# Graph network with a Mamba block: convolution folded into TensorE, B replicated by DMA, norm centred on TensorE, gate and softplus correction on GpSimd

### Which function is being tuned?

```python
def _mamba(h, ...):                       # D_INNER 256, D_STATE 16, D_CONV 4
    xz = h @ w_in
    xc, z = xz[:, :D_INNER], xz[:, D_INNER:]
    xpad = jnp.pad(xc, ((D_CONV - 1, 0), (0, 0)))
    u = jax.nn.silu(sum(xpad[k:k + L] * conv_w[:, k] for k in range(D_CONV)) + conv_b)
    dbc = u @ w_xp
    dt = jax.nn.softplus(dbc[:, :DT_RANK] @ w_dt + b_dt)
    B = dbc[:, DT_RANK:DT_RANK + D_STATE]
    C = dbc[:, DT_RANK + D_STATE:]
    dA = jnp.exp(dt[:, :, None] * A[None])
    dBu = dt[:, :, None] * B[:, None, :] * u[:, :, None]
    # scan over the rows: hst = dAt * hst + dBut ; y = hst @ Ct
    y = (ys + u * D_skip) * jax.nn.silu(z)
    return y @ w_out

# layer 0: x = x + relu(adj @ (item_feat @ W_item.T + b_item) + h @ W_user.T + b_user),  h = relu(layernorm(x))
# layer 1: x = x + mamba(layernorm_affine(relu(adj @ relu(layernorm(x)) @ gcn_w + gcn_b)))
```

### What does the change do?

The convolution is folded into the input projection: the weights of each tap are multiplied by the projection's once, and TensorE sums four shifted products (24 matmuls in place of 6) from a normed chunk that keeps three columns of the last one. B's rows go to DRAM and come back replicated over the partitions by DMA, two states at a time in three buffers, in place of a matmul for each state. The drive has one buffer in PSUM in place of two in SBUF. The gate's projection moves from step 7 to step 12. TensorE centres the norm with a matrix (identity less mean), and GpSimd takes the product with the gate and the softplus correction, in halves. The additions of GpSimd no longer wait for the following scan.

```diff
-        xc = place("layer1", "xc", [P, HALF, CW + TAPS - 1])
         decay = [pair(f"decay{k}") for k in range(2)]
-        drive = [pair(f"drive{k}") for k in range(2)]
...
-        b_all = [bank(f"b_all{i}") for i in range(2)]
+        drive = ctx.enter_context(nc.psum_tensor("drive", [P, HALF, CW], F32))
...
-            def add_up(c, m, nxt, par):
+            def add_up(c, m, par, f):
 
                 if c is None:
                     return
                 pool.wait_ge(weighed, c * NS + (m + 1))
-                if m + 1 < NS:
-                    pool.wait_ge(scanned, c * NS + (m + 2))
-                elif nxt is not None:
-                    pool.wait_ge(scanned, nxt * NS + 1)
+                if f is not None and m in LAST_FRONT:
+                    pool.wait_ge(front_dve, dve_at(f, LAST_FRONT[m]))
                 if m == 0:
                     pool.wait_ge(front_act, act_at(c, "skip1"))
                 else:
@@ -465,6 +473,27 @@
                 y = ysum[par][:, :, 0:w]
                 nc.gpsimd.tensor_tensor(y, y, weighted[m % 2][:, :, 0:w], ALU.add).then_inc(summed, 1)
 
+            def behind_drive(s, n):
+
+                if s is not None:
+                    pool.wait_ge(drive_ready, s * NS + n + 2)
+
+            def gate_half(t, h, s, n, par):
+
+                behind_drive(s, n)
+                pool.wait_ge(summed, (t + 1) * NS)
+                pool.wait_ge(front_act, act_at(t, "gate1"))
+                w = width(t)
+                y = ysum[par][:, h, 0:w]
+                nc.gpsimd.tensor_tensor(y, y, gate[par][:, h, 0:w], ALU.mult).then_inc(gated, 1)
+
+            def lost_half(f, h, s, n):
+
+                behind_drive(s, n)
+                pool.wait_ge(front_act, act_at(f, "w_less_1"))
+                w = width(f)
+                nc.gpsimd.tensor_tensor(ta[:, h, 0:w], tb[:, h, 0:w], ta[:, h, 0:w], ALU.subtract).then_inc(lost_ready, 1)
...
+                    if t is not None and n in (1, 2):
+                        gate_half(t, n - 1, s, n, par)
+                    if f is not None and n in (13, 14):
+                        lost_half(f, n - 13, s, n)
...
+            def store_b(c):
+
+                act.wait_ge(front_act, act_at(c, "b_rows"))
+                if c >= 2:
+                    act.wait_ge(drive_ready, (c - 1) * NS)
+                w = width(c)
+                nc.scalar.dma_start(b_dram[c % 2, :, 0:w], rest_s[32:32 + NS, 0:w]).then_inc(b_stored, 16)
+
+            def load_b(c, m):
+
+                if c is None:
+                    return
+                k = (c * NS + m) // 2
+                act.wait_ge(b_stored, (c + 1) * 16)
+                if k >= BSLOTS:
+                    act.wait_ge(drive_ready, 2 * (k - BSLOTS + 1))
+                w = width(c)
+                nc.scalar.dma_start(b_rep[:, k % BSLOTS, :, 0:w],
+                                    b_dram[c % 2, None, m:m + 2, 0:w].broadcast_to([P, 2, w])
+                                    ).then_inc(b_in[k % BSLOTS], 16)
...
-                        act.wait_ge(front_dve, dve_at(f, "centre"))
-                        nc.scalar.activation(g_s[:, 0:w], h_s[:, 0:w], ACT.Square).then_inc(front_act, 1)
+                        act.wait_ge(front_pe, pe_at(f, "centre"))
+                        nc.scalar.activation(g_s[:, 0:w], misc[1][:, 0:w], ACT.Square).then_inc(front_act, 1)
...
+                        for part in (norm_hi, norm_lo):
+                            if f >= 1:
+                                nc.scalar.activation(part[:, 0:PAST], part[:, CW:CW + PAST],
+                                                     ACT.Copy).then_inc(front_act, 1)
+                            else:
+                                nc.scalar.activation(part[:, 0:PAST], ident[:, 0:PAST], ACT.Copy,
+                                                     scale=0.0).then_inc(front_act, 1)
+                        act.wait_ge(front_act, act_at(f, "tail_lo"))
+                        nc.scalar.activation(norm_hi[:, PAST:PAST + w], h_s[:, 0:w], ACT.Copy).then_inc(front_act, 1)
...
+                        nc.scalar.activation(tb[:, :, 0:w], tb[:, :, 0:w], ACT.Copy, bias=-1.0).then_inc(front_act, 1)
+                    if n == 13:
+                        for h in range(HALF):
+                            act.wait_ge(front_pe, pe_at(f, f"z{h}"))
+                            if f >= 2:
+                                act.wait_ge(gated, 2 * (f - 1))
+                            nc.scalar.activation(gate[par][:, h, 0:w], misc[h][:, 0:w], ACT.Silu).then_inc(front_act, 1)
+                        nc.scalar.preload_act_table_set(EXP_LN)
...
-                dve.wait_ge(b_spread, c * NS + (m + 1))
+                k = (c * NS + m) // 2
+                dve.wait_ge(b_in[k % BSLOTS], (k // BSLOTS + 1) * 16)
                 if m == 0:
                     dve.wait_ge(front_dve, dve_at(c, "dtu"))
-
-                if m >= 2 or c >= 1:
-                    dve.wait_ge(scanned, c * NS + (m - 1))
-                w = width(c)
-                nc.vector.tensor_tensor(drive[m % 2][:, :, 0:w], dtu[par][:, :, 0:w],
-                                        b_all[m % 2][:, None, 0:w].broadcast_to([P, HALF, w]),
+                if c == 0 and m == 0:
+                    dve.wait_ge(item_kept, NC)
+
+                if m >= 1 or c >= 1:
+                    dve.wait_ge(scanned, c * NS + m)
+                w = width(c)
+                nc.vector.tensor_tensor(drive[:, :, 0:w], dtu[par][:, :, 0:w],
+                                        b_rep[:, k % BSLOTS, m % 2:m % 2 + 1, 0:w].broadcast_to([P, HALF, w]),
                                         ALU.mult).then_inc(drive_ready, 1)
...
-                    if t is not None and n == 2:
-                        w = width(t)
-                        dve.wait_ge(summed, (t + 1) * NS)
-                        y = ysum[par][:, :, 0:w]
-                        nc.vector.tensor_tensor(y, y, gate[par][:, :, 0:w], ALU.mult).then_inc(gated, 1)
...
-                        dve.wait_ge(front_pe, pe_at(f, "mean"))
-                        nc.vector.tensor_tensor(h_s[:, 0:w], h_s[:, 0:w], misc[1][:, 0:w],
-                                                ALU.subtract).then_inc(front_dve, 1)
                     if n == 4:
                         dve.wait_ge(front_act, act_at(f, "rstd"))
...
-                    if n == 7:
-
-                        dve.wait_ge(front_act, act_at(f, "tap1"))
-                        for k in range(TAPS - 1):
-                            for h in range(HALF):
-                                j = k * HALF + h
-                                if j >= HALF:
-                                    dve.wait_ge(front_dve, dve_at(f, f"conv{j - HALF}"))
-                                nc.vector.scalar_tensor_tensor(
-                                    out=u[par][:, h, 0:w], in0=xc[:, h, k:k + w], scalar=conv_w_c[:, h, k:k + 1],
-                                    in1=u[par][:, h, 0:w], op0=ALU.mult, op1=ALU.add).then_inc(front_dve, 1)
-
-                        dve.wait_ge(front_dve, dve_at(f, "conv5"))
-                        nc.vector.tensor_copy(xc[:, :, 0:TAPS - 1], xc[:, :, w:w + TAPS - 1]).then_inc(conv_tail, 1)
...
-                    if n == 12:
-
-                        dve.wait_ge(front_act, act_at(f, "one_e"))
-                        nc.vector.scalar_tensor_tensor(out=ta[:, :, 0:w], in0=tb[:, :, 0:w], scalar=1.0,
-                                                       in1=ta[:, :, 0:w], op0=ALU.subtract,
-                                                       op1=ALU.subtract).then_inc(front_dve, 1)
...
+            def three(o, hi_w, lo_w, first, last, past, w):
+
+                hi, lo = norm_hi[:, past:past + w], norm_lo[:, past:past + w]
+                nc.tensor.matmul(o, lo_w, hi, start=first, stop=False)
+                nc.tensor.matmul(o, hi_w, lo, start=False, stop=False)
+                return nc.tensor.matmul(o, hi_w, hi, start=False, stop=last)
+
+            def conv_product(h, w):
+
+                cols = slice(h * P, (h + 1) * P)
+                for k in range(TAPS):
+                    ins = three(misc[h][:, 0:w], w_conv_hi[:, k, cols], w_conv_lo[:, k, cols], k == 0, k == TAPS - 1, k, w)
+                return ins
+
+            def gate_product(h, w):
+
+                cols = slice(h * P, (h + 1) * P)
+                return three(misc[h][:, 0:w], w_z_hi[:, cols], w_z_lo[:, cols], True, True, PAST, w)
+
+            def spread_c(c, m, par):
+
+                if m >= 2 or c >= 1:
+                    pe.wait_ge(weighed, c * NS + (m - 1))
+                if m == 0:
+                    pe.wait_ge(front_dve, dve_at(c, "bc_low"))
+                    if c == 0:
+                        pe.wait_ge(pick_ready, 1)
+                w = width(c)
+                nc.tensor.matmul(c_all[m % 2][:, 0:w], pick[:, m, :], parts[par][:, 0:w], start=True,
+                                 stop=True).then_inc(c_spread, 1)
...
```

(115 more changed lines are left out.)

87 lines of the change are left out of this document (37 added, 50 removed).

### What does the profiler show before the change?

How to read it: one execution, slowest core, us unless ns; L and a number is a source line. 1 busy time by engine, 2 the same in 40 slices (tenths; PEclk the granted TensorE clock), 3 DMA queues, 4 the chain that set the end, 5 groups by cost and what they waited for, 6 DMA issues and landing times. The chain is left out here.

```text
span 3065.2 us, 29041 instructions
## 1 busy us (share of the span) xinstructions
PE 2849.3 (93%) x9873; PEld 1727.6 (56%) x9873; DVE 2747.1 (90%) x2605; ACT 1789.9 (58%) x2427; POOL 812.3 (27%) x374
## 2 busy tenths in 40 slices
PE   8999999999999999999999999999999999999742
PEld 7888888888888884444444444444444444444421
DVE  7888888888888871399999999999999999999998
ACT  6888888888888870355444444444444544445542
POOL 5100000000000002044444444444444444444444
PEclk9999999999999999999999999999999999999855
DMA  9999999999999999776666667666666766675400
GB/s 340 360 365 377 373 365 378 371 368 378 372 367 378 365 327 325 264 243 235 223 232 231 226 233 243 227 231 225 234 231 236 234 229 223 234 240 195 117 7 7
DMA packets 207432, 828.31 MB, mean 270 GB/s; under 512 B 19186, under 2 KB 79524, under 8 KB 206772
## 3 DMA queue, kind: packets, MB, share of 16 engines
q1 hardware_dynamic: 206612, 825.81, 75.3%
q0 software_dynamic: 672, 0.65, 0.1%
HBM read 816.14 MB, written 10.24 MB: 270 GB/s over the span
## 5 line engine op out<-in xcount | busy, mean ns | idle before, releaser
L1048 PE MATMUL acc<-adjb,node_h 128*128 128x512 f32 (+1 forms) x3120 | 1378.5, 590 | 0.0
L466 POOL TENSOR_TENSOR ysum<-ysum,weighted 128x1024 f32<-128x1024 f32 (+1 forms) x320 | 741.8, 2318 | 1148.7 <-DVE hist L869 1104.1
L804 DVE TENSOR_TENSOR adj_lo<-adjb,adj_hi 128x1536 fp32r<-128x1536 f32 (+1 forms) x520 | 888.5, 1728 | 165.8 <-ACT adj_hi L544 161.3
L1048 PEld LDWEIGHTS acc<-adjb,node_h 128*128 128x128 f32 x3120 | 599.9, 193 | 649.7 <-issue 624.4
L544 ACT ACTIVATE adj_hi<-adjb 128x1536 fp32r<-128x1536 f32 (+1 forms) x520 | 745.6, 1452 | 167.5 <-DMA adjb<-in_adj_main 82.3
L869 DVE TENSOR_TENSOR_SCAN hist<-decay,state,drive 128x512 f32<-128x512 f32 (+1 forms) x640 | 793.2, 1278 | 1.8 <-issue 0.4
L602 ACT ACTIVATE decay<-dt,Aneg_c 128x512 f32<-128x512 f32 (+1 forms) x640 | 419.5, 703 | 331.4 <-DVE hist L869 328.0
L1039 PE MATMUL acc<-adj_hi,item_lo 128*128 128x512 f32 (+1 forms) x1560 | 607.8, 390 | 4.7 <-DVE adj_lo L804 4.2
L1040 PE MATMUL acc<-adj_lo,item_hi 128*128 128x512 f32 (+1 forms) x1560 | 599.9, 385 | 0.0
L1041 PE MATMUL acc<-adj_hi,item_hi 128*128 128x512 f32 (+1 forms) x1560 | 599.9, 385 | 0.0
L884 DVE TENSOR_TENSOR weighted<-hist,c_all 128x1024 f32<-128x1024 f32 (+1 forms) x320 | 378.7, 1183 | 5.7 <-PE c_all L1103 5.6
(11 more groups left out here) (128 smaller groups left out, 1703.9 us busy)
## 6 DMA issues: line engine op xcount, KB each, us to landing
adjb<-in_adj_main SPq DMA_DIRECT2D x988, 768.0 KB, 5.8
adjb<-in_adj_last SPq DMA_DIRECT2D x52, 408.0 KB, 4.2
x_in<-in_x SPq DMA_DIRECT2D x19, 256.0 KB, 6.7
x_dram<-x_s SPq DMA_DIRECT2D x19, 256.0 KB, 6.7
x_in<-x_dram SPq DMA_DIRECT2D x19, 256.0 KB, 4.8
out_rows<-x_in SPq DMA_DIRECT2D x19, 256.0 KB, 5.2
node_h<-in_featT SPq DMA_DIRECT2D x3, 1280.0 KB, 9.2
adjr<-in_adj_rest SPq DMA_DIRECT2D x38, 32.0 KB, 5.4
```

The costliest lines, as they stand in the source:

```text
L466: nc.gpsimd.tensor_tensor(y, y, weighted[m % 2][:, :, 0:w], ALU.add).then_inc(summed, 1)
L804: nc.vector.tensor_tensor(adj_lo[:, slot, :, 0:w], adjb[:, slot, :, 0:w], adj_hi[:, k % SPLIT, :, 0:w].bitcast(F32), ALU.subtract).then_in ...
L1048: ins = nc.tensor.matmul(acc[par][:, 0:w], node_h[:, cols], adjb[:, slot, j, 0:w], start=(t == 0), stop=False)
```

### How long did it take before?

| | |
|---|---|
| median time | 3068.06 us |
| profiled execution | 3067.31 us, span 3065.2 us |
| TensorE busy over the span | 2849.3 us (93%) |
| VectorE busy | 2747.1 us (90%) |
| ScalarE busy | 1789.9 us (58%) |
| GpSimd busy | 812.3 us (27%) |
| adjacency load, 768 KB, issue to landing | 5.8 us (median of 988) |
| second layer | from about 1150 us to the end |

### What was predicted before the run?

TensorE was to become the bound, at 87 us a round: 54 us from eighteen full rounds and 7 from the last, less 2 for weight preparation and the first front, sum -59 us, giving 3009 us, range 2984 to 3045.

### Faster or slower?

Faster: a run takes 2.2% less time than it did.

The kernel after takes 2999.45 us (2998.36 to 3000.17) against 3068.17: a ratio of 0.9775, 95% interval 0.9758 to 0.9792, or 68.7 us less. The forecast was 3009.

What follows compares the result with a forecast made beforehand.

Steps and rivals of the forecast that it cites:

- VectorE sets the old round, TensorE the new: Second layer's steady rounds: VectorE, busy 448.8 of 450 us, sets the pace before; TensorE, near 86 us, becomes the bound after.
- The gain of a round: Second layer's full rounds: from 90 us to 87 us each, 18 x 3 = 54 us in all.
- the burst of the convolution: In each second-layer round, the convolution matmuls fall in one step; with the front's handshakes, a round is taken as 87 us.
- weight preparation and the front of the first chunk: Start of the second layer: preparing weights and the first front were to take back 2 us of the gain.
- VectorE's own need: VectorE's work in a second-layer round: about 84 us after the change, with drives and scans keeping 1.19 and 1.30 us.
- The wait of each drive for the scan before it: VectorE, with one drive buffer: each drive waits for the scan just before it, estimated 0.1 us, 1.5 a round.
- The last rounds: End of the second layer, rounds without aggregation: 7 us less.
- B by DMA never waited for: Loads of B add 4 MB a round; each 512 KB load is issued some 14 us ahead of use, no wait expected.
- The way to the other side: GpSimd's additions beside scans stretch them 17%, 7 us a round; kernel about 3080 us with the new waits; chance one in ten.
- The reason given: Why scans might not stretch: the drive, with one PSUM operand and GpSimd beside it, stays at 1192 ns.
- The 17% read off the gate product: All-SBUF VectorE operations: 1412 ns in the gate product's place, 1211 in the softplus sum's, read as a neighbour's cost.

### Why was the prediction right in its total, and where its steps missed?

**The main cause.** In the steady rounds VectorE was full (448.8 of 450 us). The change takes the convolution, the gate product, the softplus correction and the centring from VectorE, whose busy time falls from 90.7 to 83.3 us a round, and leaves TensorE's work at 85.4 us, so the round falls from 90.95 to 86.00 us, where TensorE is busy 99.3% of the time. Over the 18 rounds from the first scan to that of the last chunk but one this is -82.1 us. That TensorE sets the new round was shown from both sides: with 3.2 us more for it (the spread of C done twice) the round grew by 2.9 us, with 16 passes less for it, 3.5 us at their spacing (the low parts of the convolution left out), it fell by only 0.45, since VectorE was next and TensorE then waited for it. The start of the second layer gains 2.7 us more and its end 3.3, and 19.5 are lost in the first layer, by a placement: 82.1 + 2.7 + 3.3 - 19.5 = 68.6, the difference of the two spans. How the gain divides over the parts was run for GpSimd's part alone; the convolution and B's way by DMA were not taken back one by one.

**VectorE sets the old round, TensorE the new: right.** TensorE's work was forecast near 86 us, 0.4 more than before, and came out at 85.4, 0.9 less than before (94.9% of 90.95, at a granted clock of 0.99 against 1.00), with a round of 86.0.

**The gain of a round, 3 us forecast, 4.95 measured: mis-sized at both ends.** The old round was read as 90 us from counts of instructions in a window of 900 us; from close to close of the aggregation it is 90.95. And 1 us was set aside for the burst of the convolution and for handshakes; none was needed, for TensorE's waits are under 0.7 us a round. Eighteen rounds at 3 us gave 54; measured are 82.1. For weight preparation and the front of the first chunk 2 us were to be paid: TensorE's round with this front did grow from 76.6 to 80.3 us, by the 18 added passes at 0.21 us, with no spread of B to save there, but VectorE's first scan comes 135.3 us after the first matmul of the layer in place of 138.0, so 2.7 us were gained.

**VectorE's own need, 84 us forecast: 85.5, mis-sized.** The wait of each drive for the scan before it was estimated at 0.1 us. The gap that the profile shows is 0.106 to 0.109 (0.106 too with the drive in SBUF), but before, a drive started 0.07 us ahead of the scan's recorded end, so the wait costs 0.18 us, 2.9 us a round and not 1.5; and 0.3 us a round go into waiting for the correction on GpSimd, which was not counted. The gaps count as idle in the profile, but nothing can fill them: with the gate product and the correction put back on VectorE the round is 87.27 us, VectorE busy 85.3 and in gaps 2.0. The kernel then takes 3024.9 us, so GpSimd's part of the change is worth 25.5 us of the total.

**The first layer: not looked at, +19.5 us.** The forecast took it as untouched, since none of its instructions changed. The removal of a 32-byte constant moved its tiles from a multiple of 64 bytes to 32 past one, and a set of three matmuls that took 686 ns on average took 701. With an unused tile of 32 bytes in the constant's place the kernel takes 2978.4 us and the second layer starts at 1144.4 us as before; the same tile added to the kernel before, whose placement was good, costs it 22 us (3089.5). Which of the moved tiles matters, and why, was not tried, and no shift but 32 bytes up and down.

**The last rounds: 7 us less forecast, 3.3 measured, mis-sized.** (Counted from TensorE's last chunk the end is even 2.3 us longer, but TensorE is there 5.6 us further ahead of VectorE than before.) VectorE holds this end. The scans of the last chunk but one took 85.4 us and take 81.6, for the front beside them is that of the last chunk, 272 columns and not 512: 3.7 us less, where a full round's need fell by 5.4 (90.95 to 85.5). The scans of the last chunk and what follows took 55.6 us and take 55.9: the gate product is gone from VectorE, but its addition of the last output rows to `x` (`x_in`) now waits 6.1 us for TensorE's output product, which itself waits for GpSimd's halves of the gate product, where it waited 3.1 us after 2.2 for the sum. The lines (us in total, times, longest), before and after:

```profile
DVE x_in L924 <- PE misc L1127: 3.1, 1, 3.1
...
DVE ysum L917 <- POOL ysum L466: 2.2, 1, 2.2
```

```profile
PE misc L1187 <- POOL ysum L488: 7.5, 1, 7.5
DVE x_in L992 <- PE misc L1187: 6.1, 1, 6.1
```

**B by DMA never waited for: right.** The 512 KB loads land in 5.5 us (median), and VectorE has no wait for one.

**The way to the other side, scans slowed by GpSimd beside them: it did not come, and it was priced far too low.** The scans take 1264 ns with the addition beside them. The 1301 ns before were themselves stretched: the first scan of each pair still met the last 0.17 us of the addition and took 1.35 us, the second, alone, 1.25. The reason given, that one operand in PSUM spares an operation, was right: with the drive in SBUF and all else nearly the same, scans take 2258 ns, the round 117.2 us and the kernel 3607 us. The 17% read off the gate product was the price of a short overlap, 0.33 us with GpSimd; with the whole addition beside a pair of scans, these take 79% longer on average. The Trainium skill, page "SBUF — State Buffer", section "SBUF: two separate sides", says that a VectorE operation with two SBUF inputs and a GpSimd operation that reads SBUF share a port pair under an exclusive lock, held for the whole instruction. The traces agree: a first scan of about 1.2 us, then the addition's 2.35, then the second scan make 4.8 us, and the pair took 4.50.

The total was within 10 us because the misses cancelled, which is luck: 28 us more gained in the rounds than forecast and 5 more at the start of the second layer, against 19.5 lost in the first layer and 4 less gained at the end.

### What carries over to other kernels?

When a change relieves the engine that sets a round, first read the round's length from one repeated event to the next and add up the next engine's work for it: the round falls to that work and no further, and gaps from an engine's wait on its own last result belong to its work.

Put one operand of a VectorE operation that reads two tensors into PSUM if GpSimd must run beside it.

After a change, compare also the stages it does not touch: removing one small tile moves the address of all those placed behind it, and this case paid 19.5 us of a gain of 88 for that. Here multiples of 64 bytes were the good addresses for the first layer's matmul operands and 32 bytes past them the bad ones; an unused tile is a cheap trial.

### What did the runs show of the hardware that was not expected?

- The distance between back-to-back 128x512 matmuls of the split first layer depends on where their SBUF tiles start: 227 ns each (medians) with `item_hi`, `item_lo` and `adj_hi` at multiples of 64 bytes, 231, 236 and 230 ns with them 32 bytes lower, 230, 234 and 231 with them 32 bytes higher, at a granted clock of 1.00.
- A pair of scans beside a GpSimd addition goes from 2.45 to 4.50 us, and the addition from 2.35 to 3.26, when the scans' drive lies in SBUF and not in PSUM.
- A drive that must wait for the scan just before it on VectorE starts 0.10 to 0.11 us behind that scan's end, where one without this wait started 0.07 us ahead of it; the list of waits does not name this gap. It is not the same for every pair: the product `dtu`, which waits for `dt` just before it, starts 0.035 us behind.
